# Perceiver attention with scores contracted over 64 rows, and layer norms made in pairs and applied by ScalarE

## The edit

It does the following, all in the first attention.

- Scores: the high and the low part of the keys lie in two tensors, `khi` and `klo`, with the two heads of a pair on partitions 0 to 63 and 64 to 127. A step is six matmuls of 64 rows (high x high, low x high, high x low, each for the one head and then the other) in place of four of 128 rows; the product low x low is no longer in the sum. Two steps of scores are issued together, then two steps of weighing.
- Queries: they are scaled once, by GpSimd alone, into `qs`; 8 transposes of a batch replace 16, and 2 evacuations of each kind replace 4. The key parts are copied and subtracted over 128 partitions at once.
- `probs` has 4 buffers in place of 3.
- Norms of the groups from 3 on: VectorE computes the statistics, two sets with one chain for the reciprocal square root where two are at hand, and ScalarE applies them (`apply_norm`). The set `("h", b-1)` is still applied by VectorE. ScalarE evacuates both halves of the transposed latents from the second batch on.

```diff
...
@@ -208,26 +209,32 @@
         xnT = place(at, "xnT", [P, 2, KC, S])
-        kstack = place(at, "kstack", [P, H0, KT0 * P], F32R)
+        khi = place(at, "khi", [P, NPAIR, KT0 * P], F32R)
+        klo = place(at, "klo", [P, NPAIR, KT0 * P], F32R)
         vals = place(at, "vals", [P, KT0, D])
...
         qn = place(at, "qn", [P, TB, D])
-        qsq = place(at, "qsq", [P, TB, D])
         ssq = place(at, "ssq", [P, TB * H0])
         rq = place(at, "rq", [P, TB * H0])
-        qdup = place(at, "qdup", [P, TB * H0, 2, DH0])
-        qhi = place(at, "qhi", [P, H0, S], F32R)
-        qlo = place(at, "qlo", [P, H0, S], F32R)
+        qs = place(at, "qs", [P, TB, D])
+        qhi = place(at, "qhi", [P, NPAIR, S], F32R)
+        qlo = place(at, "qlo", [P, NPAIR, S], F32R)
         gqk = place(at, "gqk", [P, 1])
...
         lbias = place(at, "lbias", [P, 1])
-        probs = place(at, "probs", [P, 3, 2, S])
+        probs_at = at[0]
+        probs = place(at, "probs", [P, NPROB, 2, S])
+        qsq = nc.alloc_sbuf_tensor_at("qsq", [P, TB, D], F32, offset=probs_at + (NPROB - 1) * 2 * S * 4)
         psums = place(at, "psums", [P, 2, 2 * S])
...
         ctx_in = place(at, "ctx_in", [P, 2, TB, D])
+        st_pair = place(at, "st_pair", [P, 2 * TB, 6])
+        mv_pair = place(at, "mv_pair", [P, 2, 2, TB, 2])
+        rstd_pair = place(at, "rstd_pair", [P, 2, 2, TB])
+        shift_pair = place(at, "shift_pair", [P, 2, 2, TB])
...
@@ -400,18 +409,24 @@
-        ln_order = [0, 1]
-        for b in range(B):
-            ln_order.append(3 * b + 2)
-            if b + 1 < B:
-                ln_order.append(3 * b + 3)
-            if b:
-                ln_order.append(("h", b - 1))
-            if b + 1 < B:
-                ln_order.append(3 * b + 4)
-        ln_order.append(("h", B - 1))
-        ln_order.append(("c", 0))
+        ln_order = [0, 1, 2] + [("h", b) for b in range(B)] + [("c", 0)]
         ln_at = {k: i for i, k in enumerate(ln_order)}
+        ln_act_order = list(range(3, NG))
+        def norm_slot(g):
+            if g % 3 == 1:
+                return 1, (0 if g == 4 else 1)
+            return 0, (1 if g % 3 == 0 and g > 3 else 0)
+        both_by_act = [3 * b for b in range(1, B)]
+        def wait_normed(eng, g):
+            if g in ln_at:
+                eng.wait_ge(ln_applied, ln_at[g] + 1)
+            else:
+                eng.wait_ge(ln_applied_act, ln_act_order.index(g) + 1)
...
@@ -580,23 +595,25 @@
             def query_transposes(b):
-                pe.wait_ge(qdup_ready, 2 * (b + 1))
-                for h in range(H0):
-                    bank = ring.take(pe, ("qT", b, h))
+                pe.wait_ge(qs_ready, b + 1)
+                for p in range(NPAIR):
+                    bank = ring.take(pe, ("qT", b, p))
                     for t in range(TB):
-                        last = pe.transpose(bank[:, t * P:(t + 1) * P],
-                                            qdup[:, t * H0 + h, :, :].rearrange("p a d -> p (a d)"), ident[:, :])
+                        last = pe.transpose(bank[:, t * P:(t + 1) * P], qs[:, t, p * P:(p + 1) * P], ident[:, :])
                     last.then_inc(unit_done, 1)
...
                 for h in range(2):
-                    hh = 2 * p + h
-                    bank = ring.take(pe, ("s", b, p, j, h))
-                    pe.matmul(bank, kstack[:, hh, j * P:(j + 1) * P], qhi[:, hh, :], start=True, stop=False)
-                    pe.matmul(bank, kstack[:, hh, j * P:(j + 1) * P], qlo[:, hh, :],
-                              start=False, stop=True).then_inc(unit_done, 1)
+                    ring.take(pe, ("s", b, p, j, h))
+                for n, (keys, queries) in enumerate(((khi, qhi), (klo, qhi), (khi, qlo))):
+                    for h in range(2):
+                        head = slice(h * DH0, (h + 1) * DH0)
+                        last = pe.matmul(ring.bank(("s", b, p, j, h)), keys[head, p, j * P:(j + 1) * P], queries[head, p, :],
+                                         start=(n == 0), stop=(n == 2))
+                        if n == 2:
+                            last.then_inc(unit_done, 1)
...
@@ -606,9 +623,16 @@
                     last = pe.matmul(acc_psum[h * DH0:(h + 1) * DH0, m % 2, :],
-                                     vals[:, j, (2 * p + h) * DH0:(2 * p + h + 1) * DH0], probs[:, n % 3, h, :],
+                                     vals[:, j, (2 * p + h) * DH0:(2 * p + h + 1) * DH0], probs[:, n % NPROB, h, :],
                                      start=(j == 0), stop=(j == KT0 - 1), skip_group_check=True)
                 last.then_inc(pv_done, 1)
+            def weigh_two(b, p, j):
+                if j < 0:
+                    p, j = p - 1, KT0 + j
+                weigh(b, p, j)
+                weigh(b, p, j + 1)
...
@@ -705,22 +729,22 @@
                 for p in range(NPAIR):
-                    for j in range(KT0):
+                    for j in range(0, KT0, 2):
                         scores(b, p, j)
-                        if j >= 2:
-                            weigh(b, p, j - 2)
+                        scores(b, p, j + 1)
+                        if j or p:
+                            weigh_two(b, p, j - 2)
                         if j == 6 and p == 0 and b:
...
                             router(b - 1)
-                        if j == 3 and p == 1:
+                        if j == 4 and p == 1:
                             denominators(b, 0)
...
                             ranks(b - 1)
-                    weigh(b, p, KT0 - 2)
-                    weigh(b, p, KT0 - 1)
+                weigh_two(b, 1, KT0 - 2)
                 denominators(b, 1)
...
@@ -1127,18 +1151,18 @@
-                pool.wait_ge(ln_applied, ln_at[3 * b] + 1)
+                wait_normed(pool, 3 * b)
                 pool.wait_ge(small_loaded, 48)
...
-            def queries_twice(b):
+            def scale_queries(b):
...
                 if b:
-                    ring.wait_done(pool, ("qT", b - 1, H0 - 1))
-                pool.tensor_tensor(qdup[:, :, 1, :], qn[:, :, :].rearrange("p t (h e) -> p (t h) e", h=H0),
-                                   bc(rq[:, :], 2, DH0), ALU.mult).then_inc(qdup_ready, 1)
+                    ring.wait_done(pool, ("qT", b - 1, NPAIR - 1))
+                pool.tensor_tensor(qs[:, :, :].rearrange("p t (h e) -> p (t h) e", h=H0), qn[:, :, :].rearrange("p t (h e) -> p (t h) e", h=H0),
+                                   bc(rq[:, :], 2, DH0), ALU.mult).then_inc(qs_ready, 1)
...
@@ -1259,8 +1283,20 @@
                     ring.wait_done(act, ("v", g - 2, 1))
-                act.activation(xnT[:, g % 2, 1, :], ring.bank(("xT", g, 1)), ACT.Identity, bias=col(n + "_b1"),
-                               scale=col(n + "_g1")).then_inc(ring.evacuated(("xT", g, 1)), 1)
+                for k in ((0, 1) if g in both_by_act else (1,)):
+                    act.activation(xnT[:, g % 2, k, :], ring.bank(("xT", g, k)), ACT.Identity, bias=col(f"{n}_b{k}"),
+                                   scale=col(f"{n}_g{k}")).then_inc(ring.evacuated(("xT", g, k)), 1)
+            def apply_norm(g):
+                act.wait_ge(ln_stats, ln_act_order.index(g) + 1)
+                ring.wait_done(act, ("xT", g - 2, 1))
+                slot, part = norm_slot(g)
+                source = x[:, TB * (g // 3):TB * (g // 3) + TB, :] if g % 3 == 0 else ctx_in[:, g % 3 - 1, :, :]
+                for t in range(TB):
+                    last = act.activation(xn[:, g % 2, t, :], source[:, t, :], ACT.Identity, bias=shift_pair[:, slot, part, t:t + 1],
+                                          scale=rstd_pair[:, slot, part, t:t + 1])
+                last.then_inc(ln_applied_act, 1)
...
@@ -1273,8 +1309,7 @@
                     span = slice(gg * S, (gg + 1) * S)
-                    act.activation(kstack[0:DH0, 2 * p, span], bank[0:DH0, :], ACT.Copy)
-                    act.activation(kstack[DH0:P, 2 * p + 1, span], bank[DH0:P, :], ACT.Copy).then_inc(khi_ready, 1)
+                    act.activation(khi[:, p, span], bank, ACT.Copy).then_inc(khi_ready, 1)
...
@@ -1293,28 +1328,28 @@
                 if b:
-                    act.wait_ge(qdup_ready, 2 * b)
+                    act.wait_ge(qs_ready, b)
                 for i in range(2):
...
                     ring.wait_done(act, ("s", b - 1, NPAIR - 1, KT0 - 1, 1))
-                for h in range(H0):
-                    ring.wait_done(act, ("qT", b, h))
-                    act.activation(qhi[:, h, :], ring.bank(("qT", b, h)), ACT.Copy, scale=gqk[:, :]).then_inc(qhi_ready, 1)
+                for p in range(NPAIR):
+                    ring.wait_done(act, ("qT", b, p))
+                    act.activation(qhi[:, p, :], ring.bank(("qT", b, p)), ACT.Copy, scale=gqk[:, :]).then_inc(qhi_ready, 1)
...
                 n = step(b, p, j)
-                if n >= 3:
-                    act.wait_ge(pv_done, n - 2)
-                    act.wait_ge(psums_added, n - 2)
+                if n >= NPROB:
```

(103 more changed lines are left out.)

## The program it belongs to

```python
def layernorm(x, g, b):
    mu = jnp.mean(x, axis=-1, keepdims=True)
    var = jnp.mean(jnp.square(x - mu), axis=-1, keepdims=True)
    return (x - mu) * jax.lax.rsqrt(var + LN_EPS) * g + b

def rmsnorm(x, gamma):
    n = jnp.linalg.norm(x, axis=-1, keepdims=True) * x.shape[-1] ** (-0.5)
    return x / jnp.maximum(n, RMS_EPS) * gamma
...
# x: the context (4 x 1024 x 256); latents: _layernorm(x) (4 x 512 x 256); 4 heads of 64
xn = layernorm(x, ln_x_g, ln_x_b)
ln = layernorm(latents, ln_l_g, ln_l_b)
q = ln @ W_q
kv = jnp.concatenate([xn @ W_kv, ln @ W_kv], axis=1)
...
qn = rmsnorm(q, q_gamma) * SCALE
kn = rmsnorm(k, k_gamma)
sim = jnp.einsum('bhid,bhjd->bhij', qn, kn)
...
attn = jax.nn.softmax(sim.astype(jnp.float32), axis=-1).astype(sim.dtype)
out = jnp.einsum('bhij,bhjd->bhid', attn, v)
...
return out @ W_out + b_out
...
x = x + _L0_xattn_ref(ctx_1024, _layernorm(x, axis=-1), mask_BxS2_bk0, ...)
x = x + _L0_ffn_ref(_layernorm(x, axis=-1), ...)      # a mixture of 16 experts, the two best of each token
x = x + _L1_xattn_ref(_layernorm(x, axis=-1), ctx_1024, ctx_1024)
x = x + _L1_ffn_ref(_layernorm(x, axis=-1), ...)      # grouped attention and a second mixture of 16 experts
```

## Where the time went without the edit

| | before |
|---|---|
| time, median of 3 | 1001.28 us (999.89 to 1001.83) |
| profiled execution | 995.2 us, span 993.4 us |
| PE busy | 829.9 us (84%) |
| DVE busy | 726.3 us (73%) |
| ACT busy | 470.7 us (47%) |
| POOL busy | 319.0 us (32%) |
| mean granted TensorE clock | 0.924 |
| chain that ended last | PE 53%, DVE 28%, ACT 8%, issue 4% |

### One profiled run, no edit

The page is one execution under the profiler, slowest core; times in us unless marked ns, Lnnn a source line. Parts: engine busy times, 40 slices in busy tenths (PEclk is TensorE's granted clock), DMA queues, the critical chain, the costliest instruction groups (busy, mean ns, idle before and its releaser), DMA issues.

```text
span 993.4 us, 12812 instructions
## 1 busy us (share of the span) xinstructions
PE 829.9 (84%) x3954; PEld 568.1 (57%) x3954; DVE 726.3 (73%) x1921; ACT 470.7 (47%) x928; POOL 319.0 (32%) x343
## 2 busy tenths in 40 slices
PE   4899999999999999796998579989975516999990
PEld 3654475357535744474786346666653415888880
DVE  5788689898889777665554655567777976787775
ACT  2366456645664566351333133545523304676760
POOL 2100010012001100445552676133342464676740
PEclk9899999999999999877999799999997756999995
DMA  7000000000000000063996720000000321474718
GB/s 253 22 1 21 1 22 22 22 1 22 22 0 1 1 22 1 1 275 88 299 301 151 231 82 27 1 1 22 0 22 0 116 96 49 159 249 161 247 61 264
DMA packets 47793, 82.85 MB, mean 83 GB/s; under 512 B 5648, under 2 KB 36368, under 8 KB 47472
## 3 DMA queue, kind: packets, MB, share of 16 engines
q1 hardware_dynamic: 39664, 60.15, 17.7%
q0 software_dynamic: 7632, 20.85, 7.1%
q10 hardware_dynamic: 432, 1.05, 0.3%
HBM read 60.14 MB, written 21.89 MB: 83 GB/s over the span
## 4 chain that ended last, share of the span: by engine, by line
PE 53%; DVE 28%; ACT 8%; issue 4%; POOL 3%; DMA 2%; DVEq 0%; SPq 0%; ACTq 0%; POOLq 0%
PE acc_psum L608 7%; PE ring_psum L597 5%; PE ring_psum L566 4%; PE ring_psum L598 3%; PE ring_psum L551 3%; PE ring_psum L834 3%; PE ring_psum L972 2%; PE ring_psum L772 2%; PE acc_psum L772 2%; DVE rden L1753 2%; PE ring_psum L784 2%; DVE psums L1747 2%; PE ring_psum L853 2%; PE ring_psum L994 2%; PE ring_psum L628 2%
## 5 line engine op out<-in xcount | busy, mean ns | idle before, releaser
L1747 DVE TENSOR_TENSOR psums<-psums,probs 128x1024 f32<-128x1024 f32 x88 | 107.8, 1225 | 33.3 <-ACT probs L1317 26.8
L1317 ACT ACTIVATE probs<-ring_psum,mbias,rkey 128x512 f32<-128x512 f32 x128 | 92.5, 777 | 57.2 <-PE ring_psum L598 46.2
L608 PE MATMUL acc_psum<-probs,vals 128*64 128x512 f32 x384 | 100.9, 618 | 0.0
L597 PE MATMUL ring_psum<-qhi,kstack 128*128 128x512 f32 x192 | 85.0, 443 | 11.3 <-DVE rden L1753 7.7
L597 PEld LDWEIGHTS ring_psum<-qhi,kstack 128*128 128x128 f32 x192 | 36.2, 189 | 74.2 <-issue 55.2
L1148 POOL TENSOR_SCALAR rowhot<-iota,rrow 128x128 f16<-128x128 f32 x24 | 14.0, 602 | 193.9 <-DVE rtile L1825 193.9
L598 PE MATMUL ring_psum<-qlo,kstack 128*128 128x512 f32 x192 | 75.8, 395 | 0.0
L1244 POOL DMA_INDIRECT y_choices<-y,y_to x40 | 42.3, 1058 | 46.1 <-DVE y L2290 37.0
L1172 POOL DMA_INDIRECT xg<-h_rows,source x47 | 44.7, 952 | 37.8 <-PE ring_psum L764 31.7
L1317 ACT ACTIVATE probs<-ring_psum,lbias,rkey 128x512 f32<-128x512 f32 x64 | 44.4, 781 | 21.6 <-PE ring_psum L598 11.6
L834 PE MATMUL ring_psum<-ctx_t,uT 128*128 128x512 f32 x108 | 51.1, 614 | 2.8 <-ACT uT L1407 1.6
(11 more groups left out here) (408 smaller groups left out, 2035.4 us busy)
## 6 DMA issues: line engine op xcount, KB each, us to landing
w<-in_w SPq DMA_DIRECT2D x32, 512.0 KB, 5.2
y_rows<-ysb SPq DMA_DIRECT2D x47, 128.0 KB, 4.2
ctx_in<-in_ctx SPq DMA_DIRECT2D x8, 512.0 KB, 3.4
e_gu<-in_e_gu SPq DMA_DIRECT2D x1, 4096.0 KB, 13.7
ctx_t<-in_ctxT SPq DMA_DIRECT2D x8, 512.0 KB
ctx_n<-in_ctx SPq DMA_DIRECT2D x8, 512.0 KB, 5.6
y_choices<-zeros SPq DMA_DIRECT2D x1, 4096.0 KB, 16.1
y_both<-y_choices SPq DMA_DIRECT2D x16, 256.0 KB, 6.1
```

The costliest lines, as they stand in the source:

```text
L597: pe.matmul(bank, kstack[:, hh, j * P:(j + 1) * P], qhi[:, hh, :], start=True, stop=False)
L608: last = pe.matmul(acc_psum[h * DH0:(h + 1) * DH0, m % 2, :], vals[:, j, (2 * p + h) * DH0:(2 * p + h + 1) * DH0], probs[:, n % 3, h, :], ...
L1317: act.activation(probs[:, n % 3, h, :], ring.bank(key), ACT.Exp, bias=lbias[:, :] if j < TB else mbias[:, b, j - TB:j - TB + 1], scale=rke ...
L1747: dve.tensor_tensor(dst, dst, src, ALU.add).then_inc(psums_added, 1)
```

## On the chip

Run time went down by 1.6%.

| | before | after |
|---|---|---|
| time, median, same chip | 1000.59 us (4 runs) | 983.95 us (4 runs, 981.97 to 985.16) |
| ratio to before, 95% interval | | 0.984 (0.9803 to 0.9877) |
| profiled span | 993.4 us | 981.5 us |
| mean granted clock | 0.924 | 0.908 |

A second measurement of the same kernel gave 0.9847 (0.9814 to 0.988). About 16 us are gained, where 26 were forecast.

What follows compares the result with a forecast made beforehand. The prediction took TensorE to set the score loop's pace, with VectorE close behind. It summed -32 us in the loop, -3 outside and +9 lost to VectorE to -26 us, giving 975 us, range 958 to 1001.

Steps and rivals of the forecast that it cites:

- That TensorE sets the pace and that row halves overlap: Score loop: TensorE paces at 2.14 us a step; matmuls on disjoint row halves run together, six in three slots, 0.71 us.
- The size of the gross gain: Score loop: 0.24 us from matmul slots plus 0.1 from switches, 0.34 us a step on 96 steps, about 32 us.
- The slot saved: Scores of a step: six matmuls in three slots, 0.71 us where four cost 0.95, saving 0.24 us a step.
- what two steps save by sharing the change from scores to weighing and back: Score loop: grouping two steps halves the switches of about 0.2 us each, saving 0.1 us a step.
- The weight loads: Score matmuls: loads just keep up, 0.115 us each, two to a slot.
- What is gained outside the loops: Outside the score loop: fewer transposes and shorter evacuations give perhaps 3 us.
- What VectorE gives back: Score loop: VectorE's sums, norms and routing lose 2 to 3 us a batch of the gain, 9 us in all.
- The norms part as a saving: VectorE in the attention: paired norms save a chain and an application, 4 us a batch, though one block holds up sums.
- The other side: Score loop: halves do not overlap or weight loads serialize, six slots, about 1036 us; chance of any slower result 0.14.
- pairs at 0.35 us a slot: Score loop, middle outcome: each pair of matmuls takes 0.35 us a slot, ending near 1000 us; no separate chance given.

## Review

### Why the gain came, and why it was smaller than forecast

The kernel became 1.6% faster (ratio 0.984, interval 0.9803 to 0.9877, 1000.59 to 983.95 us). The main cause is that the score matmuls of two heads run at once on the two halves of the rows, with two steps issued together: a step of the score loop takes 1.73 us of TensorE in place of 2.14. With that part of the change alone (the new scores and queries, whole key parts and a fourth `probs` buffer) the kernel took 975.59 us against 997.48 (ratio 0.9775, interval 0.9742 to 0.9808). The other part, norms in pairs applied by ScalarE, took some 7 us back: alone it made the kernel before slower, 1004.33 us (ratio 1.0059, interval 1.0036 to 1.0082). How the gain divides within the score part is read from the timeline and was not measured by a kernel of its own.

- **That TensorE sets the pace and that row halves overlap** was right. Six matmuls take three slots of about 0.23 us. The Trainium skill's page "TensorEngine Tiling (Array Packing)", section "Key Properties", says that different tiles can load weights and multiply in parallel; by that rule the trace agrees, with twelve matmuls in six slots.
- **The size of the gross gain**, forecast at 0.34 us a step or 32 us, was too small: it measured 0.41 us a step, 40 us on 96 steps. The slot saved was as forecast, 0.24 us. The term that was off is what two steps save by sharing the change from scores to weighing and back, put at 0.1 us a step and measured at 0.17, of which 0.08 in the weighing (0.93 us a step where it was 1.01).
- **The weight loads**, forecast to come one after the other, two to a slot of 0.23 us, in fact run at once: two take 0.19 us together. They do keep up, for another reason than the one given.
- **What is gained outside the loops**, forecast at 3 us for fewer transposes and shorter evacuations, did not show as a shorter stretch. The eight transposes of the queries do take 1.04 us where sixteen took 1.91, but the three stretches between the loops grew by 6.1 us in all, with longer waits for the last sums (2.29 us in place of 0.73 behind the second batch) and half clock behind them.
- **What VectorE gives back**, forecast at 9 us in all, is the step that failed. The loops as a whole fell by 18.5 us and not by 40. TensorE's waits in the attention became waits for the sums (9.8 us), for free `probs` buffers (8.9) and for the expert choice (5.5), where before the largest was 7.7 us for the reciprocals. Most of this is not the work of the norms part: with every norm as before the loops fell by 22 us and the waits for the sums and the choice were 10.6 and 5.5 us.
- **The norms part as a saving** (a chain and an application, 4 us a batch off VectorE) was wrong as it was built. It does take busy time off VectorE, but it costs in two places. In the loop two sets of norms are made in one block, which stops VectorE's sums for 7.1 us, more than the four `probs` buffers bridge, and TensorE waits 1.61 and 1.35 us. And before the first loop TensorE waits 2.65 us for the norms that ScalarE applies, and the first score comes at 56.6 us where it comes at 52.9 with the norms left to VectorE. With the block in the loop taken apart into two, VectorE is busy longer (44.4 us against 42.8 in the second batch's loop) and the kernel is faster, 977.3 us (ratio 0.9767, interval 0.9731 to 0.9803). Its two middle loops then take 50.5 us each, less than the 53.4 and 53.8 with every norm as before: in pieces the lighter norms look like a gain there, by one trace of each.
- **The clock** was left out of the sum. Behind the short waits TensorE's granted clock fell to half (1.2 of 2.4 GHz): eight weighing instructions took 3.68 us in place of 1.94. The loops of the second and third batch had mean clocks of 0.92 and 0.88, where the kernel before had 1.00. With matmuls that nobody reads put into the waits the clock stayed at 1.00 there and the kernel took 976.1 us (ratio 0.9785, interval 0.9759 to 0.9811), about 6 us less than the changed kernel by the ratios, although TensorE had more to do. This is the price of the clock behind all the waits, and those at a loop's end are there without the norms part too; what share of it the norms part makes is not settled, since two traces of the changed kernel differ by 3.4 us in their loops.
- **The other side**, halves that do not overlap (1036 us) or pairs at 0.35 us a slot (1000 us), did not come.

The forecast of 26 us against some 16 measured is nearer than its parts: a gross gain 8 us too small made up for a part of what was lost beyond the 9 us.

Filling the waits, splitting the block and leaving the norms part out all end at 975.59 to 977.3 us, but not by the same way. In the traces the first two shorten the loops (from 207.1 and 203.7 us in two executions to 200.8 and 199.9) and keep the late first score; the third has the early first score and loops of 203.6 us. A kernel with the block split and the norms ahead of the first loop left to VectorE was not tried. All but the kernel with the filled waits keep the waits at the end of a loop, 1.84 us for the expert choice and 3.14 us for the sums (1.82 and 2.29 in the changed kernel's second batch). Ahead of them in that batch VectorE has the reciprocal (3.36 us), its product (0.69) and the choice (about 4.4) among sums of some 1.3 us each, with only 0.4 us to spare in a step of 1.73, where it had 0.8 in one of 2.14. That this backlog is the cause was argued from the trace and not tried by moving it.

### What to carry to other kernels

When the engine that sets the pace gets faster, price the loop again for the engine behind it, block by block: a block of work in one piece costs time if it is longer than what the buffers ahead of it hold, though the busy time as a whole falls. Count the clock with each new TensorE wait: behind two waits of 1.61 and 1.35 us the slower matmuls cost another 2.7 us here. And take a change of two parts apart: one part was worth 22 us and the other cost about 7. Take the part that costs apart once more, since half of it may be worth keeping: here the two middle loops were shortest, 50.5 us, with the lighter norms in two pieces.

### What the runs showed of the hardware that was not expected

- Matmuls on different row halves overlap even when three of one half are issued ahead of three of the other: both halves' first matmuls start within 10 ns of each other (at 74.31 us in that run), 0.33 us ahead of the second of either half, and the time stayed at that of the interleaved order (979.41 us, one run). The Trainium skill's page "TensorE: Matmul & The Clock Gate", Part 3, section "The mechanism", says that matmuls start and end strictly in program order; this run differs for matmuls on different rows, and the measurement decides.
- The clock fell to 0.50 behind waits of 1.61 and 1.35 us with about 1 us of matmuls between them. Two executions with the same waits had clocks of 0.92 and 0.97 in the same loop and spans of 981.5 and 977.7 us, so what the clock costs varies from run to run.
- The weight loads of the two row halves run at once: a pair of them took 0.19 us, where one takes 0.18. The score slots stayed at 0.23 us.

```profile
172.44 0.19 PEld L613 LDWEIGHTS ring_psum<-qhi,klo 64*128 64x128 f32 x2
```
